# One core, Trainium2: attention block and top-2 expert layer on 16 images; the last image taken through all experts, and the order of the steps computed at build time

**Trace summary.** One profiled execution on the slowest core, in us unless ns is written; L12 is line 12 of the kernel. 1 busy time (PEld: TensorE's weight loads), 2 busy tenths in 40 slices (PEclk: granted clock), 3 DMA queues, 4 the chain that ended last, 5 costly groups with the idle time before them and its releaser, 6 DMA issues. The chain is left out here.

```text
span 835.2 us, 15573 instructions
## 1 busy us (share of the span) xinstructions
PE 637.4 (76%) x3979; PEld 527.6 (63%) x3979; DVE 589.4 (71%) x2185; ACT 518.1 (62%) x1382; POOL 517.3 (62%) x536
## 2 busy tenths in 40 slices
PE   4647536889898989798989898889888787788411
PEld 2525415777877787677778777677767676677300
DVE  4688997877889888888898888887888652122211
ACT  2434325666769596868696868686867573576432
POOL 1004464352277777777777777777777777776274
PEclk9778777999999999999999999999999997899855
DMA  7400035757687988797878787888787888799322
GB/s 176 138 25 31 24 123 159 222 171 241 206 235 220 288 250 263 202 283 237 254 229 281 236 260 220 276 243 246 219 270 229 261 255 256 233 269 315 125 66 69
DMA packets 120864, 173.45 MB, mean 208 GB/s; under 512 B 20792, under 2 KB 82888, under 8 KB 120776
## 3 DMA queue, kind: packets, MB, share of 16 engines
q1 hardware_dynamic: 103352, 138.65, 54.5%
q0 software_dynamic: 16384, 33.59, 13.4%
q10 hardware_dynamic: 1040, 0.21, 0.1%
HBM read 112.86 MB, written 62.14 MB: 210 GB/s over the span
## 5 line engine op out<-in xcount | busy, mean ns | idle before, releaser
L490 POOL DMA_INDIRECT rows_in<-xf_tok,row_of x256 | 258.6, 1010 | 214.8 <-DVE row_of L944 138.3
L504 POOL DMA_INDIRECT y_rows<-rows_out,row_back x256 | 256.3, 1001 | 92.9 <-issue 77.2
L1134 PE MATMUL y_ps<-wb,hid 128*128 128x128 f32 x1472 | 202.2, 281 | 48.1 <-DVE yb L999 42.0
L1134 PEld LDWEIGHTS y_ps<-wb,hid 128*128 128x128 f32 x1472 | 187.2, 194 | 73.7 <-ACT hid L599 45.0
L599 ACT ACTIVATE hid<-h_ps,wb 128x256 f32<-128x256 f32 x368 | 160.9, 475 | 66.6 <-PE h_ps L1124 63.5
L1124 PE MATMUL h_ps<-xt,wb 128*128 128x256 f32 x736 | 195.2, 389 | 0.0
L999 DVE TENSOR_TENSOR yb<-y_ps,wb 128x256 f32<-128x256 f32 x184 | 76.8, 418 | 107.6 <-PE y_ps L1134 105.4
L1124 PEld LDWEIGHTS h_ps<-xt,wb 128*128 128x128 f32 x736 | 131.2, 196 | 17.2
L586 ACT ACTIVATE y_rows<-y_rows,share 128x128 f32<-128x128 f32 x256 | 89.5, 405 | 53.5 <-DMA y_rows<-rows_out,row_back 53.2
L1057 PE MATMUL ab<-wqkv_t,x_sb 128*128 128x392 f32 x256 | 105.6, 532 | 16.5 <-DVE gate_f L733 16.0
L544 ACT ACTIVATE qkv<-ab,root 128x392 f32<-128x392 f32 x128 | 75.3, 588 | 67.0 <-PE ab L1057 46.6
(11 more groups left out here) (174 smaller groups left out, 885.6 us busy)
## 6 DMA issues: line engine op xcount, KB each, us to landing
wb<-experts SPq DMA_DIRECT2D x184, 321.0 KB
xb<-rows_in SPq DMA_DIRECT2D x184, 128.0 KB
rows_out<-yb SPq DMA_DIRECT2D x184, 128.0 KB
rows_in<-zeros SPq DMA_DIRECT2D x78, 128.0 KB, 2.2
x_sb<-in_x_dram SPq DMA_DIRECT2D x16, 512.0 KB, 4.8
out_dram<-out_sb SPq DMA_DIRECT2D x32, 256.0 KB, 3.6
rows_in<-xf_tok,row_of POOLq DMA_INDIRECT x256
y_rows<-rows_out,row_back POOLq DMA_INDIRECT x256, 4.1
```

The costliest lines, as they stand in the source:

```text
L490: pool.indirect_dma_start(out=rows_in[group_of(n) % 2], out_offset=bass.IndirectOffsetOnAxis(ap=row_of[:, n % X1_RING, k, t:t + 1], axis=0 ...
L504: pool.indirect_dma_start(out=y_rows[:, r, k, :], out_offset=None, in_=rows_out[p % OUT_BUFS][0:BLOCKS[p] * ROWS, :], in_offset=bass.Indir ...
L1134: last = pe.matmul(y_ps[:, i * P:(i + 1) * P], hid[:, q % 2, k, i * P:(i + 1) * P], wb[:, r, HIDDEN + k * CH:HIDDEN + (k + 1) * CH], start ...
```

**Starting point.**

| | us |
|---|---|
| median of 3 runs | 835.83 |
| lowest and highest run | 833.05 and 839.36 |
| span of the profiled execution, first to last instruction | 835.2 |
| busy in it: PE, DVE, ACT, POOL | 637.4, 589.4, 518.1, 517.3 |

**Task.**

```python
# attention, channels first
xn  = ln_c(x)                                   # layer norm over channels
q, k, v = split(W_qkv @ rmsnorm(xn, g_norm))    # 4 heads of 32
q = softmax(q, over the 32 dims); k = softmax(k, over the 1024 tokens)
out = W_out @ ((k v^T) q * scale) + b_out
x   = x + rmsnorm(out, g_out)
# experts, token by token
t   = tokens(x); xf = ln_t(t)                   # layer norm over channels
cw  = top2(softmax(xf @ gate_w + gate_b))       # 2 of 8 shares are kept, the others are 0
for e in range(8):
    t += cw[:, e] * (gelu(xf @ W1[e] + b1[e]) @ W2[e] + b2[e])
```

**Patch.**

1. Image 15 (`DENSE`) is no longer routed. Its tokens stay in SBUF: PE transposes its normed tokens (D0, D1, into `x_ch`) and its 8 shares a token (W0, W1, into `cw_t`), and each of the 8 experts is applied to all 1024 tokens, in 4 chunks of 256 (32 chunks). DVE adds the down product of a chunk, times the token's share, straight into `x1_tok` (`weigh_chunk`, two instructions); the experts' biases come in at the end by one small product with `b2_sb`, summed in PSUM with the output's transpose (`join`). There is no `count`, no `place`, no scatter, block, fetch or `weigh` for it.
2. The groups are seven of two images and a last one of image 14 alone, with 15 blocks: 176 blocks. With the chunks there are 208 jobs. Four experts' chunks stand ahead of group 7's first block and four behind its last one (`DENSE_AHEAD`).
3. The slot tables are gone. `lay_out` lists every step with its queue, a length, an extra delay until its result can be used, and what it waits for; `arrange` gives each step the longest way from it to the end as its urgency (`take` has 500 more), and then plays the queues forward, each taking the most urgent step that is ready. Only the order of the steps and the bank of `ab` that each gets come out of it.
4. More buffers: three of `x_tok` instead of two, two of `qkv` instead of one, three of `xf_tok`, of `rows_in` and of `plan` instead of two, two of `y_ps` instead of one. The block transposes have no `t_ps` of their own: they draw on the four banks of `ab`. The roots are cut anew: one for the output norm alone (`root_of_size`), one for the first layer norm of one image and the second of another together (`pair_of_roots`). 21 small steps an image, as before. A send or fetch step of the queue is now a pair of DMAs. SP loads weights as a step of its own (`load_weights`), and zeroes 21 spare blocks at the start instead of 14.

The diff, cut to its core:

```diff
-GROUPS = (2,) * 8
+DENSE = (BATCH - 1,)
+ROUTED = tuple(n for n in range(BATCH) if n not in DENSE)
+GROUPS = (2,) * 7 + (1,)
...
-PERIOD = 42
...
-PE_SLOT = {"X0": 0.25, "X1": 2, "Q0": 15.25, "Q1": 16.1, "Q2": 16.45, "Q3": 17.55, "Q4": 18.65, "Q5": 20.25, "Q6": 20.85,
...
+IN_BUFS, OUT_BUFS, PLAN_RING = 3, 3, 3
+X1_RING, XF_RING, BACK_RING, YG_RING, OUT_RING = 8, 3, 3, 16, 4
+X_RING, TOK_RING, QKV_RING, PAIR_RING = 2, 3, 2, 3
+BANKS, Y_BUFS = 4, 2
...
+DENSE_AHEAD = {0: (0, 0, 0, 23, 23, 34, 46, 46), BATCH - 1: (ALL_BLOCKS - BLOCKS[-1],) * 4 + (ALL_BLOCKS,) * 4}
+JOBS = jobs()
...
+        step("ACT", a("exp_q"), 0.95, [a("q_shift")] + chain("exp_q"), 0.12, table="exp")
+        step("ACT", a("exp_k"), 0.95, [a("k_shift")] + chain("exp_k"), 0.12, table="exp")
...
+        step("PE", of("up", b), 0.87, [("x_ch1", q) if dense else ("xt", q), ("wload", w)] + old("up", 1) + old("gelu", 2), 0.25)
+        step("ACT", of("gelu", b), 0.72, [("up", b)] + old("gelu", 1) + old("down", 2), 0.12, table="gelu")
+        step("PE", of("down", b), 0.9, [("gelu", b)] + old("down", 1) + old("take", Y_BUFS), 0.2)
...
+            name = max(found, key=lambda x: (urgency[x], str(x)))
+            _, length, more, _, bank, done, kind = steps[name]
+            if kind in ("exp", "gelu") and kind != table:
+                length, table = length + 1.3, kind
...
+                base = DENSE.index(n) * CW
...
+                dve.tensor_tensor(cw[:, 0, :, :], first_of, over_experts(share[:, r, 0, :]), ALU.mult).then_inc(s_cw, 1)
+                dve.tensor_tensor(cw[:, 1, :, :], second_of, over_experts(share[:, r, 1, :]), ALU.mult).then_inc(s_gate, 1)
...
+            def weigh_chunk(b, n, e, c):
...
+                    last = dve.scalar_tensor_tensor(out=acc, in0=y_ps[:, b % Y_BUFS, i * P:(i + 1) * P], scalar=cw[:, 0, t, e:e + 1],
+                                                    in1=acc, op0=ALU.mult, op1=ALU.add)
...
-                wait(pe, s_yb, q)
+                wait(pe, s_yb, b - Y_BUFS + 1)
...
+                    pe.matmul(to[:, :], b2_sb[:, :], cw_t[:, h * HALF:(h + 1) * HALF], start=True, stop=False)
+                    for k in range(HT):
+                        last = pe.matmul(to[:, k * P:(k + 1) * P], x1_tok[:, n % X1_RING, h * HT + k, :], ident[:, :],
+                                         start=False, stop=k == HT - 1)
```

More of the change, by code:

```diff
@@ L135, in bank_order, with bank_key, favour, in_order @@
+def bank_key(name):
+    return (name[1], f"Y{name[2]}") if name[0] == "Y" else (name[1], name[0])
+def favour(name):
+    if name[0] == "take":
+        return 500.0
+    return 0.0
+START, BANK_OF, ENGINE_OF, END = lay_out()
+def in_order(engine):
+    return [name for name in sorted(START, key=lambda name: START[name]) if ENGINE_OF[name] == engine]
 def bank_order():
-    names = list(PE_SLOT) + ["Y0", "Y1"]
-    uses = [(at(n, PE_SLOT[name]), n, names.index(name), name) for n in range(BATCH) for name in PE_SLOT]
@@ L519, in _ @@
+            pool.wait_ge(s_const, POOL_CONSTS)
+            for what, n, t in in_order("POOL"):
+                if what == "send":
+                    send(n, t)
+                if what == "fetch":
+                    fetch(n, t)
         @block.scalar
@@ L553, in attention @@
                     act.activation(k, k, ACT.Exp).then_inc(s_exp_k, 1)
[L554 to L556 removed]
+                for h in [h for h in range(2) if what == f"q_ch{h}"]:
+                    act.wait_ge(s_q_tr, n * 2 + h + 1)
+                    if h == 0:
+                        wait(act, s_fin, (n - 1) * 3)
+                    act.activation(q_ch[:, n % 2, h * HALF:(h + 1) * HALF], bank(n, f"T{h}"), ACT.Copy).then_inc(s_q_ch, 1)
@@ L563, in attention @@
+                for h in [h for h in range(3) if what == f"square{h}"]:
                     if h == 0:
-                        act.wait_ge(s_root, roots(n))
+                        wait(act, s_size, SIZE * n)
                     act.wait_ge(s_fin, n * 3 + h + 1)
                     for k, t in enumerate(F_TILES[h]):
-                        act.activation(square[:, t, :], ab[:, BANK_OF[f"F{h}"], k * WIDE:k * WIDE + P], ACT.Square,
+                        act.activation(square[:, t, :], bank(n, f"F{h}")[:, k * WIDE:k * WIDE + P], ACT.Square,
@@ L580, in weigh @@
+                for h in [h for h in range(2) if what == f"cw_t{h}"]:
+                    i = DENSE.index(n)
+                    act.wait_ge(s_w_mm, i * 2 + h + 1)
+                    if i > 0 and h == 0:
+                        act.wait_ge(s_join, JOIN_OF[DENSE[i - 1], 1] + 1)
+                    act.activation(cw_t[:, h * HALF:(h + 1) * HALF], bank(n, f"W{h}")[0:EXPERTS, :], ACT.Copy).then_inc(s_cw_t, 1)
             def weigh(n, t):
-                k = n * TILES + t
+                k = sent_before(n) * TILES + t
```

1119 lines of the change are left out of this document (698 added, 421 removed).

**After the run.** The kernel now needs 4.3% less time.

The changed kernel takes 801.17 us (median of 4 runs, 799.15 to 805.03) where the kernel before takes 836.44 in the same comparison: a ratio of 0.9571, 95% interval 0.9535 to 0.9607, so 4.3% faster. The forecast was 792.5 us with a range of 764 to 822. The profiled execution took 799.15 us, its span 797.3. I take S, the start of the last scatter, and the three stages of the prediction again.

A forecast was written before the change was run, and what follows sets the result against it. POOL's queue was the clock of the whole kernel, with DVE setting the first stage and PE the end. 205 + 492 + 95 = 792 us of span gave a forecast of 792.5 us, range 764 to 822.

The forecast's parts named there:

- Stage 1: Start to POOL's first fetch (before: fifth image's first scatter), set by DVE: 205 us, between 199 and 224; gain 19 us.
- the floor of 199: Least time to the first fetch: DVE's busy 173.2 us, 14 us of tiny gaps and three waits of the start.
- the three waits of the start: DVE waits of 5.0, 4.7 and 2.4 us early in the kernel, claimed to be removed by no order.
- Stage 2: From there to the last scatter, set by POOL: 368 indirect DMAs in 485 us, plus 7 us for stalls.
- The table loads: 30 more on ACT, 38.5 us in all, 2.4 us an image: on the path nothing, or at most all of it.
- Stage 3: From the last scatter to the end: 95 us, PE's path behind the fetches' 91.5; before 125.9, gain 31 us.
- The upper bound S + 106: Latest end counted from the last scatter, with blocks at the old 2.81 us each, 9 us more.
- the 764 to 775 cases: Rival: POOL, less disturbed, needs 1.26 us per DMA in the middle: 764 us, half of it 775; chance 0.20 (below 780).
- DVE did not starve POOL: Rival: late gelus raise DVE's y_ps waits: 808 us (chance 0.25, shared with a PE-bound end), or 836 (0.07).
- the case of the broken order: Rival: planned order breaks on DVE, early takes hold the row numbers POOL's scatters need: 849 us; chance 0.06 (over 844).

The follow-up runs named there:

- e10: Changed kernel with its plan kept, only the last six stores of group 0 moved on SP to right behind their takes: 800.7 us.
- e6: Changed kernel with x_tok back to 2 buffers and the q/k/v tiles to 1, y_ps kept at 2, planned anew: 867.8 us.
- e4: Changed kernel with POOL filling a scratch tile ahead of each pair of indirect DMAs and waiting for it: 853.6 us.
- e12: Changed kernel with half of the second product left out of the computation in routed blocks 23 to 160: 802.2 us.
- e1: Changed kernel with the last image routed again, so no dense image and eight groups of two: 824.5 us.
- e7: Changed kernel planned with exp_q and exp_k each also waiting for the other's shift, 50 table loads instead of 60: 804.8 us.
- e9: Changed kernel with three experts' chunks of the dense image ahead of the last group's blocks instead of four, five behind: 806.4 us.
- e11: Changed kernel with the edits of e9 and e10 together: 799.8 us.
- e8: Changed kernel with the planner giving group 0's stores 500 us of priority, everything behind laid out anew: 815.9 us.

**Why the prediction was right, and where it was off.**

**The sum.** Predicted 205 + 492 + 95 = 792 us of span, found 211.1 + 489.2 + 97.0 = 797.3.

**Stage 1: 205 predicted, 211 found; the step that was off.** The bounds were 199 and 224. DVE is through with group 0's last block at 200.3 us, on the floor of 199, but partly by luck: the floor was 173 us busy and 12 us of waits for the three of the start, and up to 200.3 us DVE was busy for 162 us and has 26 us of listed waits. The largest of them were not in my sum:

```profile
DVE power L1162 <- ACT square L845: 5.6, 1, 5.6
DVE wqkv_c L925 <- DMA g_norm_bc<-in_L_conv_g_norm_dram: 5.5, 1, 5.5
DVE k_recip L1004 <- PE ab L1401: 5.0, 3, 2.1
...
DVE w_out_t L1120 <- PE h_ps L1517: 1.7, 1, 1.7
```

Nor were the three waits of the start such that no order removes them: the 5.0 us are now 1.7 and the 2.4 us are gone. What I had not priced is the way from there to POOL. Before, stage 1 ended in a scatter, which needs only row numbers from DVE; the new order puts a fetch there, which needs stored blocks, and that adds 10.8 us of SP's queue and landing (7.6 at best, by e10). I had written that four images stand before the first fetch, and did not ask what a fetch waits for. It matters less than it looks: e10 gave 3 us of it back, and stage 2 took them.

A third x_tok and a second q/k/v buffer were named as what lets DVE work around its waits. With them DVE is idle for 39 us of stage 1 (211 us), without them (e6) for 63 us of 229, and in the kernel before for 51 us of 224. Of the 12 us less than before, 10 lie in the first 59 us, where DVE is busy for 46.6 us instead of 36.7.

**Stage 2: 485 + 7 predicted, 489.2 found.** That POOL sets it is shown by e4 (slowed, +47 of 55 us) and e12 (PE relieved, 0). The rate was 489.2 / 368 = 1.33 us, against 1.32. Behind the first fetch POOL waited 0.6 us in it for stores, none for row numbers, and under "issue" some 4 us more than 0.30 each; I had 7 us and "under 15". The count of 368, the same before and after, was the heart of it: the 32 saved DMAs come off the last stage only, and e1 shows the same with 23 us. The end of e1's plan, 25 us behind that of the changed kernel, told this before any run.

**The table loads: hidden, as costed.** 30 more loads cost ACT 38.5 us and the kernel none that can be seen: in stage 2 POOL's waits beyond its 0.30 us are some 4 us in all, so they cannot have cost more there. e7, with ten fewer in another plan, gains nothing. By the Trainium skill (ScalarE: Activation LUTs, section What ACT_TABLE_LOAD costs) a switch is a load of about 1283 ns and a drain of about 1380 ns. The load is 1283 ns here too. A drain is not seen: the activation again starts 0.01 us behind the load (692.62 + 1.28, 693.91), and ahead of the 30 loads of L883 ACT is idle for 0.5 us in all.

**Stage 3: S + 95 predicted, S + 97.0 found**, and each step within 1 us of its place: first block S + 21 (21.4), last down product S + 58 (58.9), first fetch S + 62 (61.9), and PE behind the fetch path. The 2 us are the joins, which take 6 us with their wait where 4 were reckoned: the last chunk's product stands behind the first join, and PE waits 0.77 us for DVE's sum ahead of the second. That PE and not the fetches sets the end is shown by e9 and e11. The upper bound S + 106 was added up wrong: 9 us on S + 95 is S + 104; nothing hangs on it.

**The rivals.** POOL's rate did not fall with another order (1.33, not 1.26), so the 764 to 775 cases are out. DVE did not starve POOL: its wait for y_ps fell from 50.5 to 24.2 us. But the case of the broken order was closer than its chance of 0.06 says, in another form: with one q/k/v tile (e6) the same planner gives 868 us, beyond the 849 of that rival (856, if its 64 us are put on 792 as the other rivals' are). Row numbers do not hold POOL there behind the first fetch, as that rival had it; the plan itself is longer. I had named the buffers as what speaks against it, the second y_ps first; it is worth 9 us, x_tok and q/k/v together 67.

**What to carry to other kernels.**

Where a queue sets the long middle of a kernel, find which of its instructions stand behind the last one that others wait for: saving them shortens the end and nothing else, and the engine that was idle at the end can do their work by brute force. A search over orders and the buffers that it may use are one change, not two. Where an order is planned at build time, look at the end of the plan before the run: here it told the sign and nearly the size of six variants. And do not test one cause by changing a planner's rule, for everything behind it is laid out anew (e7, e8); move the one step by hand in the finished plan (e10).

**What was not expected of the hardware.**

TensorE's granted clock in the last stage was 0.78 before and is 0.99 now. Before, PE was busy for 65 of 127 us and part of the stage ran at the lower of the two levels, 1.2 GHz; now it is busy for 93 of 98 us and stays at 2.4 GHz. e1, with PE at 58 of 120 us, has 0.73 there. Most of the low mean is time in which PE has little to do: before, the clock was 0.52 from 786 to 836 us, with PE busy for 4.5 us of it. In e1 it is at 0.50 to 0.54 from 702 to 720 and from 770 us to the end, with PE busy for 11.6 us there. So at most half of that, 6 us of the 23 us that the dense image is worth, comes by the clock (an estimate). In stage 2 of e12, with fewer products, the clock is 0.95 instead of 0.97, but it is 0.95 in e7 too, which has all of them.

The 0.30 us behind an indirect DMA on POOL holds back the next indirect DMA but not a fill. A fill of 128 x 256 starts in it at once (820.80 + 0.94 = 821.74 us; it began at 821.75). Its own 0.33 us and the 0.27 us from it to the next DMA make 0.60 us between two DMAs, so it adds only 0.30. Other instructions were not tried there.
